# DLRM tower: sixteen embedding fields looked up on TensorE in place of seven, and the gathers in bursts

## The diff under test

Sixteen fields in four groups of four are looked up. In the first block groups 2, 3 and 1 are looked up, and the fields of group 0 are gathered; in the other four blocks all four groups are looked up. The gathers go from 528 to 392. The values of a group, which now belong to several chunks, are copied out of PSUM run by run. The slots for gathered rows go from 12 to 6. Every fourth gather waits until TensorE has finished a given cycle. The two index buffers alternate between groups; the table parts are split in place in buffers that are idle at the start; the first block's first gathers and lookups, the loads, and the transposition of the indices are put in another order.

```diff
-LOOKED = [36, 37, 38, 39, 0, 2, 3]
-GROUPS = [(9, [36, 37, 38, 39]), (0, [0, 2, 3])]
-GATHERED = [[f for f in range(CF) if CF * a + f not in LOOKED] for a in CHUNK_OF_STEP]
+GROUPS = [[36, 37, 38, 39], [0, 9, 2, 3], [28, 30, 34, 27], [16, 24, 22, 23]]
+LOOKED = [f for fs in GROUPS for f in fs]
+LOOKS = [[2, 3, 1]] + [[0, 2, 3, 1] if o <= 4 else [0, 1] for o in range(1, BLOCKS)]
+LOOKED_IN = [[f for q in LOOKS[o] for f in GROUPS[q]] for o in range(BLOCKS)]
+GATHERED = [[[f for f in range(CF) if CF * a + f not in LOOKED_IN[o]] for a in CHUNK_OF_STEP] for o in range(BLOCKS)]
...
-JOBS = [("look", 0, 0)]
+JOBS = [("look", 0, q) for q in LOOKS[0][:2]]
...
 def shares(o):
-    found = [(("mlp", o - 1, j), ZT, 7) for j in range(H1 // P)] if o else [(None, 0, 28)]
-    found.append((("look", o, 1), KC, 8))
-    found += [(("mlp", o - 1, j), MLP_DEPTH[j], w) for j, w in ((4, 4), (5, 4), (6, 1))] if o else [(None, 0, 9)]
-    return found + ([(("look", o + 1, 0), KC, 8)] if o + 1 < BLOCKS else [])
+    if o:
+        wide = 3 in LOOKS[o]
+        found = [(("mlp", o - 1, j), ZT, 5 if wide else 6) for j in range(H1 // P)]
+        found[2:2] = [(("look", o, 1), KC, 6)]
+        found = [(("look", o, 3), KC, 4)][:wide] + found
+        found += [(("mlp", o - 1, j), MLP_DEPTH[j], w) for j, w in ((4, 3), (5, 3), (6, 1))]
+    else:
+        found = [(None, 0, 10), (("look", o, 1), KC, 9), (None, 0, 15)]
+    return found + ([(("look", o + 1, q), KC, 8) for q in (0, 2) if q in LOOKS[o + 1]] if o + 1 < BLOCKS else [])
...
-X_SLOTS, R_SLOTS, P_SLOTS, Z_SLOTS, ONES = 13, 12, 6, 10, 4
+X_SLOTS, R_SLOTS, P_SLOTS, Z_SLOTS, ONES = 13, 6, 6, 10, 4
...
+BURST, LEAD = 4, 22
+BURST_AT = {}
+for _o in range(BLOCKS):
+    _all = [(n, i) for n, (o, c) in enumerate(TURNS) if o == _o
+            for i in range(0, ROWS[o] // P * len(GATHERED[o][c]), BURST)]
+    _len = FIRST_CYCLE[_o + 1] - FIRST_CYCLE[_o]
+    for _m, _b in enumerate(_all):
+        _turn = next(g for g in TURN_AT if TURNS[_b[0]] in TURN_AT[g])
+        BURST_AT[_b] = min(FIRST_CYCLE[_o] + _m * _len // len(_all) - LEAD, _turn - 6)
...
             for n, (o, c) in enumerate(TURNS):
                 if n >= R_SLOTS:
                     pool.wait_ge(turned, n - R_SLOTS + 1)
-                for f in GATHERED[c]:
+                for i, f in enumerate(GATHERED[o][c]):
                     field = CF * CHUNK_OF_STEP[c] + f
                     for t in range(ROWS[o] // P):
+                        begun = BURST_AT.get((n, i * (ROWS[o] // P) + t), 0)
+                        if begun > 0:
+                            pool.wait_ge(summed, begun)
                         nc.gpsimd.indirect_dma_start(
...
             def keep_look(o, q):
-                N, (J, fs) = ROWS[o], GROUPS[q]
-                n = o * CHUNKS + CHUNK_OF_STEP.index(J)
-                if n >= X_SLOTS:
-                    act.wait_ge(multiplied, last_use(n - X_SLOTS))
+                N, bank = ROWS[o], look_bank(o, q)
                 act.wait_ge(ones_used, LOOK_PART[(o, q, KC - 1)] + 1)
...
+                for J, f, s, count in looked_runs(q):
+                    n = o * CHUNKS + CHUNK_OF_STEP.index(J)
+                    if n >= X_SLOTS:
+                        act.wait_ge(multiplied, last_use(n - X_SLOTS))
+                    last = nc.scalar.activation(x_T[f * DIM:(f + count) * DIM, x_slot(o, J), 0:N],
+                                                bank[s * DIM:(s + count) * DIM, 0:N], ACT.Copy)
...
             def look(o, q, k):
...
                 for part in range(3):
-                    for s, field in enumerate(fs):
-                        f = field - CF * J
-                        last = nc.tensor.matmul(misc[f * DIM:(f + 1) * DIM, 0:N],
-                                                tabs[0:KP, LOOKED.index(field), part, k * DIM:(k + 1) * DIM],
+                    for s in range(CF):
+                        last = nc.tensor.matmul(bank[s * DIM:(s + 1) * DIM, 0:N],
+                                                tabs[0:KP, CF * q + s, part, k * DIM:(k + 1) * DIM],
                                                 ones[:, n % ONES, s, 0:N],
...
-            for k in range(KC):
-                look(0, 0, k)
+            for o, c in TURN_AT[-2]:
+                turn(o, c)
+            for q in LOOKS[0][:2]:
+                for k in range(KC):
+                    look(0, q, k)
+            pe.wait_ge(idx_T_made, 2)
```

## The program it belongs to

```python
e = jnp.stack([tbl_f[ids[:, f]] for f in range(40)], axis=1)          # 2048 x 40 x 32
iidx, jidx = jnp.triu_indices(40, k=1)                                # 780 pairs
z = jnp.einsum('bpd,pde,bpe->bp', e[:, iidx], bilinear_matrices, e[:, jidx])
h = jnp.concatenate([z, dense_ctx], axis=1)                           # 780 + 16
h = jnp.maximum(h @ W_top1 + b_top1, 0.0)                             # 512
h = jnp.maximum(h @ W_top2 + b_top2, 0.0)                             # 256
y = h @ W_top3                                                        # 2048 x 1
```

## Baseline

| what | before |
|---|---|
| median of 3 runs | 786.89 us (786.32 to 787.28) |
| profiled execution, its own time / its span | 785.95 us / 784.2 us |
| TensorE busy (matmuls) | 702.2 us, 90% |
| VectorE busy | 564.3 us, 72% |
| GpSimd busy | 511.6 us, 65% |
| mean granted clock of TensorE | 0.972 of full speed |

### Profiler output for the unedited kernel

One profiled execution on the slowest core, in us unless ns is written; L12 is line 12 of the kernel. 1 busy time (PEld: TensorE's weight loads), 2 busy tenths in 40 slices (PEclk: granted clock), 3 DMA queues, 4 the chain that ended last, 5 costly groups with the idle time before them and its releaser, 6 DMA issues.

```text
span 784.2 us, 18185 instructions
## 1 busy us (share of the span) xinstructions
PE 702.2 (90%) x7942; PEld 273.1 (35%) x7942; DVE 564.3 (72%) x584; ACT 76.3 (10%) x136; POOL 511.6 (65%) x535
## 2 busy tenths in 40 slices
PE   2577678958999999999999999999999999998988
PEld 1343444322323332322233233322233234444445
DVE  3666777645779889667688888677788797557660
ACT  2100010100000110100000100000001000110111
POOL 6777777777777777777777777777777777300000
PEclk8689999978999999999999999999999999999999
DMA  4974312100000201100001101101001001000000
GB/s 80 130 105 100 55 25 40 16 14 14 14 15 15 34 15 33 23 16 14 14 15 27 20 14 27 17 14 15 14 13 24 14 14 15 9 2 2 2 2 2
DMA packets 61370, 20.30 MB, mean 26 GB/s; under 512 B 46349, under 2 KB 60486, under 8 KB 61292
## 3 DMA queue, kind: packets, MB, share of 16 engines
q0 software_dynamic: 16896, 8.68, 8.4%
q1 hardware_dynamic: 44395, 10.46, 7.5%
HBM read 19.07 MB, written 0.04 MB: 24 GB/s over the span
## 4 chain that ended last, share of the span: by engine, by line
PE 44%; POOL 36%; issue 13%; DVE 5%; DMA 1%; ACT 0%; DVEq 0%
POOL rows L348 36%; PE U L564 15%; PE bank_z L581 12%; PE misc L611 11%; DVE prod L485 5%; PE misc L519 2%; PE U L542 2%; PE U L611 2%; DVE ones L469 1%; DMA idx<-in_ids 0%; DMA rows<-in_tbl,idx 0%; PE bank_z L589 0%; ACT h L402 0%; ACT y L406 0%; DVEq L478 0%
## 5 line engine op out<-in xcount | busy, mean ns | idle before, releaser
L485 DVE TENSOR_TENSOR prod<-U,x_T 128x1024 f32<-128x1024 f32 (+1 forms) x458 | 499.9, 1134 | 169.7 <-PE U L564 169.4
L348 POOL DMA_INDIRECT rows<-in_tbl,idx x528 | 510.8, 967 | 163.7 <-issue 160.6
L564 PE MATMUL U<-x_T,W 32*128 32x512 f32 (+1 forms) x2116 | 258.2, 550 | 47.1 <-DVE prod L485 42.0
L581 PE MATMUL bank_z<-prod,select 128*32 128x512 f32 (+1 forms) x2100 | 238.6, 523 | 0.0
L564 PEld LDWEIGHTS U<-x_T,W 32*128 32x128 f32 x2116 | 96.1, 186 | 167.3 <-DVE prod L485 106.0
L611 PE MATMUL misc<-z,W 128*32 128x512 f32 (+1 forms) x952 | 124.8, 530 | 0.0
L581 PEld LDWEIGHTS bank_z<-prod,select 128*32 128x32 f32 x2100 | 48.1, 109 | 156.4 <-DVE prod L485 84.7
L519 PE MATMUL misc<-ones,tabs 125*32 125x512 bf16 (+1 forms) x1050 | 72.1, 351 | 11.1 <-DVE ones L469 11.1
L469 DVE TENSOR_SCALAR ones<-idx_wide,row_of 125x2048 bf16<-125x2048 f16 (+3 forms) x100 | 59.8, 619 | 16.5 <-PE misc L519 13.2
L542 PE MATMUL U<-ident,rows 128*32 128x128 f32 x1056 | 46.5, 285 | 16.7 <-DMA rows<-in_tbl,idx 16.7
L611 PEld LDWEIGHTS misc<-z,W 128*32 128x32 f32 x952 | 35.6, 111 | 59.6 <-issue 55.9
(11 more groups left out here) (35 smaller groups left out, 60.6 us busy)
## 6 DMA issues: line engine op xcount, KB each, us to landing
rows<-in_tbl,idx POOLq DMA_INDIRECT x528, 2.4
idx_wide<-idx_rows SPq DMA_DIRECT2D x3, 500.0 KB
idx_wide<-idx_rows SPq DMA_DIRECT2D x3, 375.0 KB
prod<-in_tbl SPq DMA_DIRECT2D x4, 156.2 KB
W<-in_W_top SPq DMA_DIRECT2D x1, 512.0 KB
idx_wide<-idx_rows SPq DMA_DIRECT2D x2, 250.0 KB
prod<-in_tbl SPq DMA_DIRECT2D x3, 125.0 KB
idx_wide<-idx_rows SPq DMA_DIRECT2D x2, 187.5 KB
```

The source lines that it names most:

```text
L348: nc.gpsimd.indirect_dma_start(out=rows[:, n % R_SLOTS, t, f, :], out_offset=None, in_=tables[field][:, :], in_offset=bass.IndirectOffsetO ...
L485: last = nc.vector.tensor_tensor(prod[:, (2 * g + h) % P_SLOTS, 0:R, m * N:(m + n) * N].rearrange("p r (m n) -> p r m n", m=n), U[:, at:at ...
L564: last = nc.tensor.matmul(U[:, at + r % 2, m * N:(m + 1) * N], W[r * DIM:(r + 1) * DIM, at_W:at_W + P], x_T[r * DIM:(r + 1) * DIM, x_slot( ...
L581: last = nc.tensor.matmul(bank_z[r * DIM:(r + 1) * DIM, 0:N], sel, prod[:, (2 * g + r // 2) % P_SLOTS, r % 2, m * N:(m + 1) * N], start=(k ...
```

## Measured

New time over old: 1.0644, so slower.

The changed kernel takes 837.98 us, the median of 9 runs (834.23 to 842.69), where the kernel before took 787.09 us beside it: a ratio of 1.0644, with a 95% interval of 1.0618 to 1.0670. It is slower by 51 us.

The account below looks back on a forecast made before the run. It took gathers to bound the beginning, with TensorE then as full as GpSimd. About 37 us more on TensorE against about 41 us back, plus some filled gaps, put it a little below a draw: 779 us, between 752 and 806.

Parts of the forecast that it names:

- about 37 us more work on TensorE: Whole run, TensorE: 49 us of added lookups less 12 us from fewer transposes, some 10 us per 512-row block.
- 7.5 more groups of lookups at 6.5 us each, 49 us: TensorE: 15.5 groups of 512 rows against 8, each 120 lookup matmuls costing 6.5 us; 7.5 more cost 49 us.
- VectorE has room for 60 us of one-hots: VectorE: 90 more one-hots, about 60 us, fit because it was busy 125.3 of 155 us in the third block.
- Part of the added matmuls fills gaps where TensorE waits for VectorE's products: TensorE's waits for VectorE's products: some added matmuls should fit there, putting the forecast a little below a draw.
- 272 fewer transposes, 12 us back: TensorE: 272 fewer transposes at 46.5/1056 us each give back 12 us.
- Some 41 us back: 16.7 of waits for gathers, 9 of clock, 15 of idle time at the start: TensorE: 16.7 us of gather waits, 9 us of low clock, 15 us of idle time in the first 142 us return.
- The way to the other side that was named: Whole kernel: TensorE truly full, nothing fills, start longer by eight more tables, giving 800 us; chance of slower 0.38.

## Review

### Why the prediction was wrong

The main cause: each group of lookups takes time on TensorE and on VectorE in the same cycles, and the prediction charged TensorE alone. A 512-row group cost about 9.6 us, not 6.5, and the gathers that it replaced had held up only one of the four later blocks. With one of the four groups gathered again in the four later blocks the kernel took 804.3 us against 838.0. With a third of the lookup matmuls it took 830.9 us, with one-hots cut short to 64 of their 512 or 256 columns 819.7, and with both 788.9, within half a per cent of the kernel before (786.8).

Point by point, the prediction said 779 us, from about 37 us more work on TensorE against 41 us of idle time and low clock to be had back, and a little from gaps that fill.

- **7.5 more groups of lookups at 6.5 us each, 49 us.** As TensorE's own time this was right: counted record by record, lookup matmuls moved the end of TensorE's work forward by 55.1 us before and by 105.7 us after, 50.6 more. As the price in time it was too low. Taking one group out of the four later blocks gave back 9.6 us for each 512-row group, 7.0 of them TensorE's busy time and the rest waiting. The price depends on what is already in the cycle: a 512-row cycle took 2.6 us without an extra part before, and after the change 2.86 us with one lookup part and 3.47 us with two. (A part is a tenth of a group's lookup, or a piece of the network, put into a cycle.) Before, there were 58 parts for 55 cycles; after, 78, so that nearly all added parts fell into cycles that had one already.
- **VectorE has room for 60 us of one-hots, since it was busy 125.3 of 155 us.** This is the step that failed: a term of 60 us was put at nothing. VectorE takes the one-hots in order with the products that TensorE waits for, and it in turn waits for lookups to free a buffer (30.5 us after, 13.2 before). TensorE's waits for products rose from 42.0 to 61.1 us; with short one-hots they were 41.9 us, and the kernel took 18 us less. With a third of the lookup matmuls TensorE was busy 16.4 us less in the third block, and the block became only 3.4 us shorter.
- **Part of the added matmuls fills gaps where TensorE waits for VectorE's products.** The opposite happened, since the same lookups load VectorE too. In the third block before there was hardly a gap to fill: TensorE was idle for 3.5 of 172.1 us, and after the change for 6.7 of 188.5.
- **272 fewer transposes, 12 us back.** They gave 4.2 us of busy time (46.5 to 42.3). A chunk's transposes write four separate groups of partitions, and their records overlap: 264 records of 0.27 us each moved TensorE's end of work forward by 8.1 us in the third block before, and 192 by 7.8 us after, for nine chunks in both. Here, taking a field out of a chunk shortened next to nothing as long as another of its fields stayed. The Trainium skill, "TensorEngine Tiling (Array Packing)", Key Properties, says that different tiles can execute weight loads and matmuls in parallel; the trace agrees that these records overlap, with 264 x 0.27 = 72 us of records in 8.1 us, though that is a factor of nine, more than four groups side by side would give.
- **Some 41 us back: 16.7 of waits for gathers, 9 of clock, 15 of idle time at the start.** The first two were about right in kind and somewhat high: the kernel before with 126 of its 528 gathers left out, all in the four later blocks, took 767.8 us, 19 us less, and 17.4 of them in the second block, whose clock rose from 0.95 to 1.00. The third was wrong: the start and the first block together became 11.4 us longer, where 15 us less were expected. Gathers did hold the first block before, as the prediction read it, but the lookups put in their place cost more: with a third of the matmuls and short one-hots the first block took 115.3 us, against 124.5 in the changed kernel and 114.6 before.
- **The way to the other side that was named**, a TensorE truly full, no gap filled and a start made longer by the tables (nine more, not eight), 800 us, had the direction; it priced lookups at the same 6.5 us, and VectorE's part of them is missing in it.

The miss of 59 us (838 against 779) adds up by the runs: the change without its gain on gathers costs 70 us (767.8 to 838.0) where 37 were expected, 19 us came back where 41 were expected, and the 4 us of filled gaps did not come. The 9.6 us of a group, measured in the four later blocks, times 7.5 gives 72 us, close to these 70; that it comes so close is partly luck, since the price is not the same in every block. The last block, with half a group more than before, became 12.5 us longer, and the third, with two more, 16.4. The bursts have no part in it: without them the kernel took 839.6 us. What stays open is how the 9.6 us would fall with more buffers for one-hots or with the network's parts spread otherwise. In the last block some of the cost seems to come from packing: even with a third of the matmuls and short one-hots it took 111.8 us against 104.5 before, and 11 of its cycles hold no extra part while others hold four.

### What to carry to other kernels

Price an added piece of work by the cycle into which it falls, on every engine that it touches: one piece in a cycle was worth about 0.25 us here, a second one 0.4 to 0.7. When two engines feed each other, removing the load of one can show little (7 us, 18 us) though both together show 49; so test them together before calling either innocent. And before taking work off an engine that is always busy, find the stretches in which others really wait for it: of the four blocks in which gathers were left out, one gave 17 of the 19 us.

### What was not expected of the hardware

The granted clock of TensorE was lower where its work was cut. With a third of the lookup matmuls the mean clock was 0.959, against 0.982 in the changed kernel; in the first block 0.87 against 0.93:

```profile
28.40:152.80 124.40, 85.38 (x1127) 46.27 (x1127) 91.29 (x104) 18.95 (x37) 82.31 (x80) 0.87 0.39 77
```

The records show stretches at the lower of the two levels, 1.2 GHz, most of them in the first 170 us. The longest lasts from 13.4 to 44.1 us, and TensorE's matmuls were busy for 17.3 of these 30.7 us. So part of what that run might have saved in its first blocks may have gone to the clock; how much was not measured. The third block, at 1.00, was only 3.4 us shorter than in the changed kernel, so the clock is not why it saved so little.
